# Self-attention scores computed in both orientations, with stacked rounded operands and maxima added through a diagonal

### What is the reference?

```python
q = _heads(x @ Wq + bq)
k = _heads(x @ Wk + bk)
v = _heads(x @ Wv + bv)
att = jnp.einsum('bhqd,bhkd->bhqk', q, k) * scale
att = jnp.where(causal[None, None], att, -jnp.inf)
y = jnp.einsum('bhqk,bhkd->bhqd', jax.nn.softmax(att, axis=-1), v)
...
x = x + _L0_attn_ref(_layernorm(x, axis=-1), ...)
x = x + _L0_xattn_ref(_layernorm(x, axis=-1), ctx_512, ...)
x = x + _L0_ffn_ref(_layernorm(x, axis=-1), ...)
```

### What was edited?

A head's 8 rows of queries (and of keys) are repeated four times over 32 rows by the weights. ScalarE rounds half of these rows to fp32r (the other half is scaled to zero), VectorE subtracts the result from the projection, so that the 32 rows hold rounded parts and remainders in the four combinations, and one fp32r matmul over 32 rows adds up the products. The scores are computed twice: queries down the partitions, for the maxima; and keys down the partitions, for the exponentials. The negated maxima are multiplied into an identity matrix by GpSimd and added to the second scores by a matmul with a matrix of ones. The exponentials then stand in the orientation that the mixing needs, and go straight to its tile. Three PSUM banks rotate, and the output stages take slots among them.

```diff
+            def round_operands(p, i):
+                low = head_of[:, 4 + i % 2:5 + i % 2]
+                src, _ = part_of(p, i)
...
+                    last = nc.scalar.activation(high[:, i % 2, :], src, ACT.Identity, bias=bias(B_ZERO), scale=low)
+            def take_operands(p, i):
...
+                    last = nc.vector.tensor_tensor(out=to, in0=src.rearrange("p (a n) -> p a n", a=2),
+                                                   in1=high[:, i % 2, :].bitcast(F32).rearrange("p (a n) -> p a n", a=2),
+                                                   op=ALU.subtract)
             def project(p):
...
-                nc.tensor.matmul(to[:, 0, 0:T], wq, h, start=True, stop=True)
-                nc.tensor.matmul(to[:, 1, 0:T], wk, h, start=True, stop=True)
+                for i in range(4):
...
+                    for n in range(2):
+                        last = nc.tensor.matmul(src[:, n * T:(n + 1) * T], weight(block + 2 * i + n), h,
+                                                start=True, stop=True)
+            def set_diagonals(u):
+                pool.wait_ge(maxed, u + 1)
+                if u >= 2:
+                    pool.wait_ge(shifted, u - 1)
+                nc.gpsimd.tensor_tensor(out=diag[:, u % 2], in0=ident[:].unsqueeze(1).broadcast_to([P, 4, P]),
+                                        in1=negmax[:, u % 2, 0:4].bitcast(F32).unsqueeze(2).broadcast_to([P, 4, P]),
+                                        op=ALU.mult).then_inc(diag_set, 1)
+            def multiply_first(u):
...
+                for n, q, k in heads_of(u):
+                    nc.tensor.matmul(s[:, n, 0:P], q[:, 0:P], k[:, 0:P], start=True, stop=True, skip_group_check=True)
+                for n, q, k in heads_of(u):
+                    nc.tensor.matmul(s[:, n, P:384], q[:, P:T], k, start=False, stop=True, skip_group_check=True)
+            def multiply_last(u):
...
+                for n, q, k in heads_of(u):
+                    nc.tensor.matmul(s[:, n, 0:T], k[:, 0:P], q, start=True, stop=True, skip_group_check=True)
+                for n, q, k in heads_of(u):
+                    nc.tensor.matmul(s[:, n, T:384], k[:, P:T], q[:, P:T], start=False, stop=True, skip_group_check=True)
+            def mask_last(u):
+                for n in range(2):
+                    nc.tensor.matmul(diagonal_blocks(slot_of("last", u)[:, n]), causal[:],
+                                     ident_b[:].unsqueeze(1).broadcast_to([P, 2, P]), start=False, stop=True,
+                                     skip_group_check=True)
             def shift(u):
...
+                for n in range(2):
+                    nc.tensor.matmul(s[:, n, 0:T], ones_r[:], diag[:, u % 2, 2 * n:2 * n + 2, :], start=False, stop=True,
+                                     skip_group_check=True)
+                    last = nc.tensor.matmul(s[:, n, T:384], ones_r[:], diag[:, u % 2, 2 * n + 1, :], start=False, stop=True,
+                                            skip_group_check=True)
             def exponential(u):
...
+                    nc.scalar.activation(prob_t[:, u % 4], slot_of("last", u)[:, :, 0:384], ACT.Exp,
+                                         scale=(DIM // HEADS) ** -0.5).then_inc(exped, 1)
             def turn(u):
...
-                        for b in range(3):
-                            last = nc.tensor.transpose(p_prob[:, n, b * P:(b + 1) * P],
-                                                       p[:, n * 384 + b * P:n * 384 + (b + 1) * P], ident[:])
```

More of the change, by code:

```diff
@@ L132, in attention_weights @@
         w[:, A_BIAS + n] = np.asarray(inp["L0_xattn_" + name])
+    for n, name in enumerate(("bq", "bk")):
+        b = np.asarray(inp["L0_xattn_" + name]).reshape(4, 4, 1, 8)
+        w[:, A_BIAS + B_SELF + 4 * n:A_BIAS + B_SELF + 4 * n + 4] = \
+            np.broadcast_to(b, (4, 4, 4, 8)).transpose(0, 2, 3, 1).reshape(P, 4)
     return w
@@ L329, in attention_blocks, with is_cross, slots_of_step @@
     last_of = (7, 15, 27, 39)
[L332 to L340, removed]
+    TURN_OUT_AT = {10: 0, 18: 1, 30: 2}
+    TURN_NORMED_AT = {11: 0, 19: 1, 31: 2}
+    PROJECT_OUT_AT = {12: 0, 20: 1, 33: 2}
+    TOKENS_AT = {1: 1, 14: 2, 22: 3, 36: 4}
+    PROJECT_AT = {2: 1, 14: 2, 22: 3}
+    CROSS_AT = {16: 0, 22: 1}
+    WEIGHTS_AT = {25: 0, 26: 1}
+    def is_cross(u):
+        return unit[u][1]
+    def slots_of_step(u):
+        out = []
+        if u + 1 < UNITS and not (is_cross(u) and is_cross(u + 1)):
+            out.append(("unit" if is_cross(u + 1) else "first", u + 1))
+        if not is_cross(u):
+            out.append(("last", u))
+        for kind, at in (("outs", TURN_OUT_AT), ("normed", TURN_NORMED_AT), ("final", PROJECT_OUT_AT),
+                         ("tokens", TOKENS_AT), ("queries", PROJECT_AT), ("keys", PROJECT_AT), ("values", PROJECT_AT),
+                         ("cross", CROSS_AT)):
+            if u in at and (kind, at[u]) != ("tokens", 4):
+                out.append((kind, at[u]))
+        return out
+    SLOTS = 3
+    slots = [[("tokens", 0), ("queries", 0), ("keys", 0), ("first", 0), ("values", 0)], []]
     for u in range(UNITS):
-        slots.append(("unit", u))
-        if u in behind:
-            slots.append(behind[u])
+        slots[u >= first_of[3] - 1] += slots_of_step(u)
+    FIRST_SLOT = (-slots[0].index(("unit", first_of[2] + 8)) % SLOTS, 0)
+    assert slots[1].index(("unit", first_of[3] + 8)) % SLOTS == 0
     with ExitStack() as ctx:
@@ L446, in opens_bank, with part_of @@
             return all((self_head(v, n)[0] // 2, v % 2) != (g // 2, u % 2) for v in range(u - unit[u][2], u))
-        def turns_at_end(u):
-            return u in (15, UNITS - 1)
+        def part_of(p, i):
+            src = slot_of("keys" if i % 2 else "queries", p)[:, i // 2, :]
+            to = (k_s if i % 2 else q_s)[:, i // 2 * 2:i // 2 * 2 + 2, tokens_of(p % 2)]
+            return src, to
         @block.sync
@@ L502, in _ @@
                 split_weights(nc, t_layer, 0, half)
+            for u in range(first_of[3], first_of[3] + 8):
+                set_diagonals(u)
+            nc.gpsimd.memset(t_layer.k_pairs[:], 0.0).then_inc(t_layer.pads_set, 1)
             for m in range(2):
@@ L603, in square_first @@
                 square_projection(nc, t_layer, m)
-            for u in range(UNITS - 1):
+            for u in range(UNITS):
+                if u and is_cross(u - 1):
+                    copy_out(u - 1)
+                if u in TURN_NORMED_AT:
+                    take_normed(TURN_NORMED_AT[u])
                 if u in TOKENS_AT:
                     take_tokens(TOKENS_AT[u])
+                if u - 1 in PROJECT_OUT_AT:
+                    take_roots(PROJECT_OUT_AT[u - 1] + 2)
                 if u == UNITS - 3:
@@ L609, in _ @@
                     round_first()
[L610 to L622, removed]
-                                         slot_of("unit", u)[:, 0, :], ACT.Exp).then_inc(exped, 2)
-                else:
-                    act.wait_ge(maxed_first, selfs_before(u) + 1)
-                    exponential(u, 0)
-                    if u and not turns_at_end(u - 1):
-                        copy_out(u - 1)
-                    act.wait_ge(maxed, u + 1)
-                    exponential(u, 1)
@@ L809, in _ @@
                     norm(k + 2, x_out if k >= 2 else x_mid)
-                if u and not turns_at_end(u - 1):
-                    copy_out(u - 1)
-                if u in PROJECT_OUT_AT:
-                    moments_of_outputs(PROJECT_OUT_AT[u])
                 if u - 2 in last_of:
@@ L840, in free_slot @@
             def free_slot(kind, n):
-                i = slots.index((kind, n)) - 2
+                part = (kind, n) in slots[1]
+                i = slots[part].index((kind, n)) - SLOTS
                 if i < 0:
                     return
-                kind, n = slots[i]
-                if kind == "unit":
-                    pe.wait_ge(exped, 2 * (n + 1))
-                elif kind == "project":
-                    pe.wait_ge(keys_set, n + 1)
-                    pe.wait_ge(operands, 2 * n + 2)
-                    pe.wait_ge(values_set, n + 1)
+                kind, n = slots[part][i]
+                if kind == "first":
+                    pe.wait_ge(maxed, n + 1)
+                elif kind in ("last", "unit"):
+                    pe.wait_ge(exped, n + 1)
+                elif kind == "queries":
+                    pe.wait_ge(operands, 4 * n + 3)
+                elif kind == "keys":
+                    pe.wait_ge(operands, 4 * n + 4)
+                elif kind == "values":
+                    pe.wait_ge(values_set, n + 1)
+                elif kind == "tokens":
+                    pe.wait_ge(h_set, n + 1)
+                elif kind == "outs":
+                    pe.wait_ge(o_normed, halves_normed(n))
+                elif kind == "normed":
+                    pe.wait_ge(on_set, n + 1)
+                elif kind == "final":
+                    pe.wait_ge(y_set, n + 1)
```

(119 more changed lines are left out.)

460 lines of the change are left out of this document (218 added, 242 removed).

### What does the profiler show before the change?

One profiled execution on the slowest core, in us unless ns is written; L12 is line 12 of the kernel. 1 busy time (PEld: TensorE's weight loads), 2 busy tenths in 40 slices (PEclk: granted clock), 3 DMA queues, 4 the chain that ended last, 5 costly groups with the idle time before them and its releaser, 6 DMA issues. The chain is left out here.

```text
span 607.5 us, 14676 instructions; the slowest of 8 cores (605.1 to 607.5 us)
## 1 busy us (share of the span) xinstructions
PE 575.0 (95%) x5490; PEld 456.3 (75%) x5490; DVE 446.4 (73%) x904; ACT 372.7 (61%) x735; POOL 330.7 (54%) x314
## 2 busy tenths in 40 slices
PE   9999998987899999999999999999998999999986
PEld 7666675775678887878878778787786878868775
DVE  5767755778886886868868688686886877868733
ACT  4677756655654747667476674766746668466442
POOL 2730000047693963969639696396962969728400
PEclk9999999998899999999999999999999999999999
DMA  8300000026122045220452204522045230412300
GB/s 186 134 1 1 2 2 1 1 80 188 57 80 56 11 128 182 70 72 10 129 182 70 71 9 122 189 71 71 6 117 198 54 88 1 113 29 52 89 1 17
DMA packets 33061, 44.65 MB, mean 73 GB/s; under 512 B 5344, under 2 KB 31968, under 8 KB 32224
## 3 DMA queue, kind: packets, MB, share of 16 engines
q1 hardware_dynamic: 19168, 31.13, 18.8%
q10 hardware_dynamic: 13824, 12.59, 6.3%
HBM read 18.27 MB, written 0.26 MB: 31 GB/s over the span
## 5 line engine op out<-in xcount | busy, mean ns | idle before, releaser
L290 POOL TENSOR_TENSOR t_w_attn<-t_w_attn 128x256 f32<-128x256 f32 x96 | 79.0, 827 | 128.2 <-ACT t_w_attn L279 121.8
L295 POOL TENSOR_TENSOR t_attn_in<-t_v_attn 128x512 f32<-128x512 f32 x96 | 130.4, 1368 | 21.4 <-DVE f_laid_k L1636 12.0
L1299 POOL TENSOR_TENSOR f_prob<-f_prob,f_rden 128x512 f32<-128x512 f32 x48 | 52.5, 1095 | 77.0 <-DVE f_rden L1658 77.0
L1994 PE MATMUL t_ps<-t_y_t,t_w_vo 128*128 128x256 f32 x384 | 90.4, 380 | 0.8 <-ACT t_y_t L1452 0.8
L285 DVE TENSOR_TENSOR t_v_attn<-t_ps,t_straight 128x512 f32<-128x512 f32 x96 | 65.7, 685 | 29.6 <-ACT t_w_attn L279 16.2
L1994 PEld LDWEIGHTS t_ps<-t_y_t,t_w_vo 128*128 128x128 f32 x384 | 72.7, 190 | 11.2 <-ACT t_y_t L1452 1.4
L279 ACT ACTIVATE t_w_attn<-t_ps 128x512 f32<-128x512 f32 x96 | 57.0, 595 | 36.0 <-PE t_ps L274 33.0
L272 PE MATMUL t_ps<-t_xs_hi,t_wqk_hi 128*128 128x256 f32 x192 | 64.3, 335 | 2.5 <-issue 1.9
L286 DVE TENSOR_TENSOR t_v_attn<-t_ps,t_crossed 128x512 f32<-128x512 f32 x96 | 65.2, 679 | 0.0
L1892 PE MATMUL t_ps<-t_w_attn,t_head_ones 128*128 128x256 f32 x192 | 57.7, 391 | 0.0
L578 ACT ACTIVATE a_prob<-t_ps,a_negmax 128x128 f32<-128x128 f32 (+1 forms) x128 | 47.0, 427 | 16.0 <-DVE a_negmax L751 9.1
(11 more groups left out here) (194 smaller groups left out, 1237.1 us busy)
## 6 DMA issues: line engine op xcount, KB each, us to landing
t_raw<-w_layers SPq DMA_DIRECT2D x6, 2632.0 KB, 12.3
t_k_pairs<-f_laid_k SPq DMA_DIRECT2D x192, 64.0 KB, 2.1
t_q_pairs<-f_laid_q ACTq DMA_DIRECT2D x96, 128.0 KB, 2.3
t_w_attn<-w_attn SPq DMA_DIRECT2D x1, 576.0 KB, 5.2
t_trig<-consts SPq DMA_DIRECT2D x1, 512.0 KB, 7.1
t_attn_in<-x SPq DMA_DIRECT2D x2, 128.0 KB, 3.4
out<-stream SPq DMA_DIRECT2D x1, 256.0 KB, 2.4
t_w_attn<-w_attn SPq DMA_DIRECT2D x1, 196.0 KB, 4.5
```

The lines of the kernel that those rows point to most:

```text
L290: nc.gpsimd.tensor_tensor(out=t.sqs[:, m % 2], in0=t.sq[:, m % 2, 0], in1=t.sq[:, m % 2, 1], op=ALU.add)\
L295: nc.gpsimd.tensor_tensor(out=t.rot[:, k % 3], in0=t.up[:, k % 2], in1=t.vp[:, k % 2, ::-1, :], op=ALU.add)\
L1994: last = nc.tensor.matmul(p_att, w_vo[:, layer_of(it) % 2, head, :], y_t[:, head, :], start=(head == 0), stop=(head == HEADS - 1))
```

### How long did it take before?

| what | value |
|---|---|
| median of 3 runs | 609.73 us (609.48 to 611.11) |
| span of the profiled execution, slowest core | 607.5 us (605.1 to 607.5 over the cores) |
| TensorE matmuls busy | 575.0 us (95%) |
| VectorE busy | 446.4 us (73%) |
| ScalarE busy | 372.7 us (61%) |
| GpSimd busy | 330.7 us (54%) |

### Faster or slower?

New time over old: 1.0404, so slower.

The changed kernel took 636.53 us (median of 4 runs, 633.37 to 654.62), the kernel before, run beside it, 609.61 us. The run of 654.62 us was in the slower state, with one die at clocks of 0.918 to 0.932, and the ratio leaves it out. The ratio is 1.0404, with a 95% interval from 1.0361 to 1.0446: by it the change costs about 24.6 us (the two medians are 26.9 us apart), and the time lies outside the predicted range.

What follows compares the result with a forecast made beforehand. TensorE was taken to bound the first 150 us or so. Gains of 10 to 12 and perhaps 4 us, less 10, 2 and 1 to 2 us, were summed to about 3 us gained: 606.5 us, between 595 and 620.

Steps and rivals of the forecast that it cites:

- the side of the gains: Attention stage, first 150 us or so: cheaper units save 10 to 12 us, blocking output-stage waits that go perhaps 4 us.
- A projection group costs 2.7 us more: Query and key projections: eight float32 matmuls instead of two, 0.53 us each, about 2.7 us extra, four times: 10 us lost.
- 32 units give 10 to 12 us: Attention unit loop: a unit takes 1.9 to 2.0 us against 2.3, so 32 units save 10 to 12 us.
- The feared opposite: Attention units: fp32r matmuls of 128 columns cost as much as float32 ones; a unit stays at 2.3 us, time 621 us.
- The blocking waits for the output stages go, 4 us: Attention stage: the blocking waits for the output stages disappear, a gain of perhaps 4 us.
- The start costs 2 us: Kernel start: the first group waits for more weights, rounding and subtracting, a loss of 2 us.
- GpSimd's tables stall the diagonals, 1 to 2 us: GpSimd in the attention stage: tables and weight splits stand between two sets of diagonals, 1 to 2 us of stall.
- The rival named ahead: Attention units: dear fp32r matmuls or a slow diagonal loop keep units at 2.3 us, time 621 us; slower had chance 0.33.

### Why was the prediction wrong?

The main cause of the 24.6 us is the wider preparation of queries and keys. "At full clock" means here core spans with a mean clock of at least 0.992, and each kernel is set against the kernel before on the same chip (605.9 and 605.1 us). With small matmuls put into the early waits, the changed kernel took 622.7 us at full clock, 16.8 us more than the kernel before. With the preparation of the three later groups left out as well it took 608.7 us, 3.6 us more: these three groups cost 13.2 us. The kernel before spends at most 2.6 us on the queries and keys of the same groups, so at least 10.6 us are net. The second cause is TensorE's clock, some 7 us: the changed kernel's cores ran at 0.975 to 0.980 and took 627 to 631 us, against 622.7 us at full clock. The rest, about 6 us, is a later start less the little that the cheaper unit brought; these two sizes were read from intervals in the traces and not run by themselves.

The largest miss of the sum is on the side of the gains: 14 to 16 us were forecast from cheaper units and fewer waits. Between the first mixing and the last, which spans all but the first few units, the new structure without later preparation took 96.9 us against 100.2 us, at full clock. That is 3.3 us less, and up to 1.7 us of it are the old kernel's own projections in that stretch. The prediction also summed its terms at their best: they give 0 to 3 us gained, and it took 3.

- **A projection group costs 2.7 us more.** The step counted TensorE's passes (eight float32 matmuls in place of two) and took the engines behind them for free. For the passes the size was right, in part by luck: a matmul was priced at 0.53 us and some overlap taken off, and they take 0.44 us each, 3.53 us for eight, so six more are 2.6 us. But ScalarE's roundings of 3.96 us and VectorE's subtractions end 1 us and more behind them, and hold all three banks. The second of the later groups adds 5.1 us between two mixings, 10.33 against 5.26 us, the third 4.9 us, and the first, which has half as many roundings, 3.5 us on one core and 4.5 us on another. With the passes alone, at a clock of 0.81, a group added 4.1 us, an estimated 3.4 us at full clock. The term was 8 us for the three groups and measured 10.6 to 13.2. The hint stood in the diff: twice as many roundings for the second block, since each needs its own bias. The Trainium skill (FP8 and Floating Point Precision, "TensorE Precision Notes") counts four passes for a float32 product. The trace agrees: the float32 matmuls of 256 columns took 0.44 us each, and bfloat16 stand-ins of that size 0.11 us each.
- **32 units give 10 to 12 us.** A steady unit became cheaper, as forecast, but it takes 2.12 us against 2.35, 0.23 us less and not 0.3 to 0.4: the shift takes 0.60 us where 0.35 was put down. The feared opposite, fp32r at 128 columns as dear as float32, did not happen. Only six units of the first group run so undisturbed. Over the stretch between the mixings TensorE's work fell from 93.9 to 86.9 us, but its idle time rose from 6.3 to 10.0 us.
- **The blocking waits for the output stages go, 4 us.** They were replaced. With two kinds of scores and the stages in turn on three banks, TensorE waited ten times, 4.1 us, for the exponential to leave the bank that the next scores need, and 5.3 us more at the cross units. Between the first mixing and the last the waits of 0.2 us and more add up to 9.4 us without later preparation, against 4.8 us in the old kernel. The prediction read the order of the units and not what one inserted stage does to the turns.
- **The start costs 2 us.** With its share of the projections the forecast had 4.7 us here. With no preparation of later groups and at full clock the first mixing began at 24.0 and 24.6 us, against 18.2 to 19.1 us on the cores of the old kernel: some 5.5 us later, though the old kernel has the queries and keys of a second group ahead of it. The first scores came 1.6 us late (11.76 against 10.12 us in the two profiles). The first group's own wider preparation lies in this start and was not left out by itself. That the first units have no older work to hide the path over maxima, diagonal and shift is an argument and was not run.
- **GpSimd's tables stall the diagonals, 1 to 2 us.** They do not: GpSimd was done at 100.4 us, and the next diagonal was not wanted until 109.3.
- **The clock was not in the sum.** The diff took out the small matmuls in the early waits, and made stretches in which TensorE waits for another engine. The granted clock was 0.50 from 14 to 26 us and fell again on all eight cores of the profiled execution: from 60 us on one, in 110 to 120 us on six and in 120 to 130 us on one. In the old kernel the same small matmuls alone, taken out, cost 0.69% (615.0 us), while its cores at full clock still took 605.7 us. The Trainium skill (TensorE: Matmul & The Clock Gate, "What's actually happening") has the low clock as the default state, which activity releases; by that rule a stage in which waits replace matmuls loses twice. The runs agree: with most of the projection passes left out and the chain behind them kept, the kernel took 649.4 us, 13 us more than with them, at mean clocks of 0.934 to 0.965.

The rival named ahead, a unit that stays at 2.3 us with projections as plain loss at 621 us, came near the time at full clock (622.7 us). Its effect was right, as next to nothing was gained on the units, but not its mechanism: neither dear fp32r matmuls nor the diagonals held them up.

### What carries over to other kernels?

Price the preparation of an operand over every engine it passes, and ask which buffers it holds until the last of them is done: here TensorE's passes were about two thirds of the cost, and ScalarE's roundings with VectorE's subtractions, during which no bank was free, the rest. When stages share rotating buffers, write down for each insertion whose buffer comes next: here cheaper units gave 6.9 us less work and only 3.3 us less time. And when a change moves waits onto TensorE, read its clock core by core: compare cores of equal clock for the structure, and count the clock as a cost of its own, since on 8 cores the slowest decides.

### What did the runs show of the hardware?

- The clock is not a property of the program alone. In one execution of the changed kernel with small matmuls in the early waits, the same instructions took 621.7 us on core 4 (clock 0.997) and 632.2 us on core 0 (0.974), which fell to 0.50 in 70 to 80 us. A line through the 32 core spans of the changed kernel gives 4.0 us for 0.01 of mean clock.
- The low clock of a start can outlast its cause. In the changed kernel the clock was 0.50 from 14 to 26 us and 1.00 from 28 us, behind eight float32 matmuls in a row (23.03 to 28.58 us). In the two kernels without small matmuls that lacked these passes, it stayed at 0.50 in 30 to 50 us on five and on four of the eight cores.
- In the two kernels that had both the small matmuls and less preparation, most cores stood at 0.81 from 12 to 160 us, between the levels of 1.2 and 2.4 GHz. Both ran on another chip than the four other kernels that were tried, and on it the kernel before had a die at 0.81 to 0.85 in one run of seven, so whether the edits or the chip set this off is open. The Trainium skill (TensorE: Matmul & The Clock Gate, "Seeing it yourself") describes a throttle of a whole die to 13/16 of the clock, 0.81, once three of its cores run dense matmuls. The value agrees; but with all later preparation left out, cores 2 and 3 stayed at 0.994 and 0.995 in an execution in which cores 0 and 1 of their die had 0.948 and 0.945, so here, where the measurement decides, the fall did not take the whole die.
- With 24 float32 matmuls replaced by bfloat16 ones of a quarter of the time the kernel was slower, 649.4 against 636.5 us. Its cores had mean clocks of 0.934 to 0.965; those of the changed kernel's profiled execution had 0.975 to 0.980.
